# Graph attention on one core: two of eight heads turned on VectorE and regrouped by DMA, and the value product in blocks of two key tiles

### What is the reference?

```python
B, N, D, H = 8, 1024, 256, 8;  DK = D // H
q, k, v = (x @ W.T + b for each of the three), reshaped to (b, H, n, DK)
logits = einsum('bhqd,bhkd->bhqk', q, k) / sqrt(DK)
logits = logits + log(clip(adj, 1e-8, None))[:, None, :, :]
attn = softmax(logits, axis=-1)
out = einsum('bhqk,bhkd->bhqd', attn, v).transpose(0, 2, 1, 3).reshape(b, n, d)
out = out @ Wo.T + bo
return layer_norm(x + out, gamma, beta)
```

### What does the change do?

Heads 4 and 5 are "turned": their four units of a pair have no TensorE transposes and no copy out of PSUM. VectorE transposes their probabilities in 32x32 blocks, SBUF to SBUF, into `turned_probs`, and 16 transfers of 128 KB a pair put each block of 32 partitions where it belongs in `probs_T[1]`; the value product reads those two heads by strides. The 16 units run in another order, with the turned ones at steps 0, 3, 6 and 9. All of the first quad is done after step 11. The value product of each quad now comes in four blocks of two key tiles, at steps 12 to 15 and at steps 3 to 6 of the next pair. Of the 24 bank copies that a pair has left, VectorE makes four and ScalarE twenty (before: 32 copies, 13 and 19). The adjacency is clipped and logged in place in three slots; Q and K are stored by depth, and their loads are three transfers per group of heads and four and two per pair. GpSimd now does the layer norm ahead of the second clip, the bias of x and the second `widen`. Left out below: names, the counters of the semaphores, the loads of Q and K, and the same renaming of x's two halves.

```diff
-LOG_STEPS = (11, 14)
+LOG_NEXT_STEP = 9
+LOG_STEP = 2
+ADJ_SLOTS = 3
...
+ORDER = ((4, 0), (0, 0), (1, 0), (5, 0), (2, 0), (3, 0), (4, 1), (0, 1),
+         (1, 1), (5, 1), (2, 1), (3, 1), (6, 0), (7, 0), (6, 1), (7, 1))
+TURNED_HEADS = (4, 5)
+TURNED_UNITS = QT * len(TURNED_HEADS)
+EARLY = 6
...
+QUAD_FIRST = (0, 12)
+QUAD_LAST = (11, 15)
+SECOND_TILE = 6
+PV_PREV = {3: (0, 1), 4: (2, 3), 5: (4, 5), 6: (6, 7)}
+PV_CUR = {11: (), 12: (0, 1), 13: (2, 3), 14: (4, 5), 15: (6, 7)}
+INV_STEPS = (13, 2)
+NORM_STEPS = (0, 7)
+OUT_STEPS = (8, 10)
...
+PROJ_STEPS = (0, 6, 9)
...
+VECTOR_TAKES_A = (12, 13, 14, 15)
...
-PV_STEPS = {1: (0,), 2: (1,), 3: (2,), 4: (3, 4), 5: (5,), 6: (6,), 7: (7,)}
-INV_STEP = 5
-OUT_STEP = 10
-PROJ_STEPS = (6, 8, 15)
...
-SCALAR_TAKES_A = (0, 7, 9)
...
-def unit(j):
-    return 2 * (j // 4) + j % 2, (j % 4) // 2
...
+def bank_uses(g):
+    has_prev, has_cur, projecting = g > 0, g < PAIRS, g < PAIRS - PPB
+    order = []
+    for j in range(UNITS):
+        if has_cur and not turned(j):
+            order.append(("a", j))
+        if j == INV_STEPS[1] and has_prev:
+            order.append(("inv", 1))
+        if j == INV_STEPS[0] and has_cur:
+            order.append(("inv", 0))
+        if j in OUT_STEPS and has_prev:
+            order.append(("out", OUT_STEPS.index(j)))
+        if j in PROJ_STEPS and projecting:
+            order.append(("proj", PROJ_STEPS.index(j)))
+        if has_cur and not turned(j):
+            order.append(("b", j))
+    return order
...
+def evacuator(item):
+    return "vector" if item[0] == "a" and item[1] in VECTOR_TAKES_A else "scalar"
...
+        turned_probs = sb("turned_probs", [P, GROUPS, len(TURNED_HEADS), KT, QT, DK])
...
-        adj_in = [sb(f"adj_in{t}", [P, N]) for t in range(QT)]
-        log_adj = [sb(f"log_adj{t}", [P, N]) for t in range(QT)]
+        adj_log = [sb(f"adj_log{s}", [P, N]) for s in range(ADJ_SLOTS)]
...
+            def regroup(g, i):
+                if i == 0:
+                    if g > 0:
+                        sp.wait_ge(pv_done, QUADS * g)
+                    sp.wait_ge(turned_ready, TURNED_UNITS * (g + 1))
+                placed = probs_T[1][:, 0:len(TURNED_HEADS)].rearrange("p h k q -> p (h k q)").rearrange(
+                    "p (i n) -> p i n", i=GROUPS)
+                for gr in range(GROUPS):
+                    sp.dma_start(placed[gr * DK:(gr + 1) * DK, i, :],
+                                 turned_probs[i * DK:(i + 1) * DK, gr].rearrange("p h k t r -> p (h k t r)")
+                                 ).then_inc(regrouped, 16)
...
+                regroup(g, 0)
+                if 2 * g + 3 < QT * PAIRS:
+                    sp.wait_ge(logits_ready, UNITS * g + 14)
+                    load_adj(2 * g + 3)
...
+                    if quad == 1:
+                        pe.wait_ge(regrouped, REGROUPS * (g + 1))
...
                 for hh in range(QH):
+                    if quad * QH + hh in TURNED_HEADS:
+                        probs = probs_T[quad][:, 0:len(TURNED_HEADS)].rearrange("p h k q -> p (h k q)").rearrange(
+                            "p (i h k t r) -> p h k t i r", i=GROUPS, h=len(TURNED_HEADS), k=KT, t=QT)[:, hh, kt]
+                    else:
+                        probs = probs_T[quad][:, hh, kt, :]
                     mm = nc.tensor.matmul(attn[hh * DK:(hh + 1) * DK, 0:PAIR],
                                           v_sb[:, quad, kt, hh * DK:(hh + 1) * DK],
-                                          probs_T[quad][:, hh, kt, :], start=(kt == 0), stop=(kt == KT - 1))
+                                          probs, start=(kt == 0), stop=(kt == KT - 1))
...
+                    if has_cur and not turned(j):
                         pe.wait_ge(probs_ready, UNITS * g + j + 1)
-                        free(("a", j))
+                        ring_free(g, ("a", j))
                         transposes(g, j, 0)
-                    for kt in PV_STEPS.get(j % HALF, ()):
-                        if j < HALF and has_prev:
+                    if has_prev:
+                        for kt in PV_PREV.get(j, ()):
                             values(g - 1, b - 1 if i == 0 else b, 1, kt)
-                        if j >= HALF and has_cur:
+                    if has_cur:
+                        for kt in PV_CUR.get(j, ()):
                             values(g, b, 0, kt)
...
+            def turn(g, j):
+                head, t = unit(j)
+                dve.wait_ge(probs_ready, UNITS * g + j + 1)
+                if j == 0 and g > 0:
+                    dve.wait_ge(regrouped, REGROUPS * g)
+                nc.vector.transpose(turned_probs[:, :, TURNED_HEADS.index(head), :, t, :].rearrange("p g k r -> p k g r"),
+                                    neg_logits[j % LSLOTS][:].rearrange("p (k g r) -> p k g r", k=KT, g=GROUPS)
+                                    ).then_inc(turned_ready, 1)
...
+                        if turned(j):
+                            turn(g, j)
...
-                    clip(g + 1)
+                    clip(QT * (g + 1))
                 if has_cur:
                     widen(g, 0)
+                if has_prev:
+                    layer_norm(g - 1, g == 1)
+                if has_next:
+                    clip(QT * (g + 1) + 1)
                 if has_cur:
                     pool.wait_ge(x_loaded, 16 * (g + 1))
                     nc.gpsimd.tensor_tensor(x_bo[:], x_bo[:], bo_row[:].unsqueeze(1).broadcast_to([P, QT, D]),
                                             ALU.add).then_inc(x_bo_ready, 1)
                     widen(g, 1)
```

More of the change, by code:

```diff
@@ L55 @@
+EARLY = 6
[8 more added lines that the diff above has]
+PROJ_STEPS = (0, 6, 9)
 OUTS_PAIR = len(PROJ_STEPS)
-SPLIT_STEP = 3
+SPLIT_STEP = 12
 assert OUTS_PAIR * PPB == OUTS * HALVES
-RING = 3
[L63 to L72, removed]
@@ L99, in bank_of, with unit, quad_of, turned @@
-def bank_of(use):
-    return USES.index(use) % RING
+RESID_STEPS = (9, 11)
+STATS_STEPS = (10, 12)
+VECTOR_TAKES_A = (12, 13, 14, 15)
+def unit(j):
+    return ORDER[j]
+def quad_of(j):
+    return ORDER[j][0] // QH
+def turned(j):
+    return unit(j)[0] in TURNED_HEADS
+RING = 3
+def bank_uses(g):
[15 more added lines that the diff above has]
+    return order
@@ new lines, in evacuator, with evacuated @@
+def evacuator(item):
+    return "vector" if item[0] == "a" and item[1] in VECTOR_TAKES_A else "scalar"
+RING_ORDER = [(g, item) for g in range(PAIRS + 1) for item in bank_uses(g)]
+PLACE = {entry: n for n, entry in enumerate(RING_ORDER)}
+EVACS = {"vector": [0], "scalar": [0]}
+for _g, _item in RING_ORDER:
+    for _engine, _counts in EVACS.items():
+        _counts.append(_counts[-1] + (_item[0] in "ab" and evacuator(_item) == _engine))
+def evacuated(g, item, engine):
+    return EVACS[engine][PLACE[g, item] + 1]
@@ L131, in graph_attention @@
         k_stack = sb("k_stack", [P, H, N], F32R)
-        q_stack = [sb(f"q_stack{q}", [P, QH, PAIR], F32R) for q in range(QUADS)]
+        q_early = sb("q_early", [P, EARLY, PAIR], F32R)
+        q_late = sb("q_late", [P, H - EARLY, PAIR], F32R)
         v_sb = sb("v_sb", [P, QUADS, KT, P])
@@ L187, in graph_attention @@
         stored = [sem(f"stored{s}") for s in range(2)]
-        k_loaded = [sem(f"k_loaded{i}") for i in range(H // 2)]
-        q_loaded = [sem(f"q_loaded{q}") for q in range(QUADS)]
+        k_loaded = [sem(f"k_loaded_{n}") for n in ("0123", "45", "67")]
+        q_loaded = [sem(f"q_loaded_{n}") for n in ("early", "late")]
         v_loaded = [sem(f"v_loaded{q}") for q in range(QUADS)]
-        adj_loaded = [sem(f"adj_loaded{t}") for t in range(QT)]
+        adj_loaded = [sem(f"adj_loaded{s}") for s in range(ADJ_SLOTS)]
         x_loaded = sem("x_loaded")
@@ L202, in graph_attention @@
         scalar_evac = sem("scalar_evac")
+        turned_ready = sem("turned_ready")
+        regrouped = sem("regrouped")
         inv_ready = sem("inv_ready")
@@ L222, in over_pairs, with straight_units, turned_units @@
             body(PAIRS, B, 0, True, False, False, False)
+        def straight_units(g, j):
+            return (UNITS - TURNED_UNITS) * g + sum(not turned(x) for x in range(j + 1))
+        def turned_units(g, j):
+            return TURNED_UNITS * g + sum(turned(x) for x in range(j + 1))
+        REGROUPS = 16 * GROUPS * GROUPS
         block = ctx.enter_context(nc.Block())
@@ L246, in _, with load_k, q_rows, load_q_early @@
             sp.dma_start(wo[:], woT.rearrange("(c p) n -> p c n", p=P)).then_inc(consts_in, 16)
[L248 to L262, removed]
+            def load_k(heads, b):
+                first, count = ((0, 4), (4, 2), (6, 2))[heads]
+                rows = (k_dram[first // QH * 2 * P:(first // QH + 1) * 2 * P, b * N:(b + 1) * N]
+                        .rearrange("(p h) t -> p h t", h=QH)[:, first % QH:first % QH + count, :])
+                stack = k_stack[:, first:first + count, :].bitcast(F32)
+                sp.dma_start(stack[0:QUARTER], rows).then_inc(k_loaded[heads], 16)
```

(141 more changed lines are left out.)

171 lines of the change are left out of this document (84 added, 87 removed).

### What did one profiled run look like?

How to read it: one execution, slowest core, us unless ns; L and a number is a source line. 1 busy time by engine, 2 the same in 40 slices (tenths; PEclk the granted TensorE clock), 3 DMA queues, 4 the chain that set the end, 5 groups by cost and what they waited for, 6 DMA issues and landing times.

```text
span 1293.8 us, 26904 instructions
## 1 busy us (share of the span) xinstructions
PE 1258.2 (97%) x10368; PEld 881.2 (68%) x10368; DVE 1033.0 (80%) x1876; ACT 1056.8 (82%) x1844; POOL 433.1 (33%) x359
## 2 busy tenths in 40 slices
PE   5899999999999999999999999999999999999996
PEld 5667677666767667667676776767677676666663
DVE  4788888888787888878888788888878888788883
ACT  3788888888888888888888888888888888888983
POOL 1223123443233442243442234432334422334424
PEclk9799999999999999999999999999999999999999
DMA  8833384334742367423663327543366333742210
GB/s 269 235 105 116 112 200 155 115 106 146 209 144 82 123 165 201 132 96 110 183 193 123 107 94 203 163 133 118 101 178 188 115 107 117 194 123 81 83 34 25
DMA packets 119741, 177.39 MB, mean 137 GB/s; under 512 B 10560, under 2 KB 82752, under 8 KB 119616
## 3 DMA queue, kind: packets, MB, share of 16 engines
q1 hardware_dynamic: 119616, 175.68, 46.1%
HBM read 126.36 MB, written 49.28 MB: 136 GB/s over the span
## 4 chain that ended last, share of the span: by engine, by line
PE 94%; DVE 2%; DMA 1%; ACT 1%; SPq 1%; POOL 0%; issue 0%; POOLq 0%; ACTq 0%; DVEq 0%
PE ring L495 37%; PE attn L515 22%; PE score L459 18%; PE ring L402 7%; PE ring L534 5%; PE ring L413 3%; PE ring L525 2%; DVE proj_out L724 1%; ACT proj_out L622 1%; PE proj L402 1%; DMA k_stack<-k_parts 1%; DMA k_parts<-k_out 0%; DMA x_raw<-xT 0%; SPq L252 0%; DVE neg_logits L752 0%
## 5 line engine op out<-in xcount | busy, mean ns | idle before, releaser
L495 PE MATMUL ring<-ident,neg_logits 128*128 128x128 f32 x4096 | 627.0, 277 | 5.8 <-DVE proj_out L724 4.6
L752 DVE CUSTOM_DVE_ANT_0 neg_logits<-score,log_adj 128x1024 f32<-128x1024 f32 x512 | 620.6, 1214 | 10.0 <-PE score L459 8.9
L639 ACT ACTIVATE neg_logits<-neg_logits,neg_max 128x1024 f32<-128x1024 f32 x512 | 591.8, 1156 | 36.4 <-DVE neg_max L752 28.4
L495 PEld LDWEIGHTS ring<-ident,neg_logits 128*128 128x128 f32 x4096 | 483.7, 141 | 202.2 <-issue 70.8
L690 ACT COPY probs_T<-ring 128x512 f32<-128x512 f32 x608 | 344.7, 585 | 116.3 <-PE ring L495 108.6
L807 DVE COPY probs_T<-ring 128x512 f32<-128x512 f32 x416 | 287.3, 691 | 160.5 <-PE ring L495 152.2
L459 PE MATMUL score<-k_stack,q_stack 128*128 128x512 f32 x1024 | 366.4, 439 | 10.1 <-DMA q_stack<-q_parts 8.3
L515 PE MATMUL attn<-probs_T,v_sb 128*32 128x256 f32 x4096 | 312.9, 389 | 0.7 <-ACT probs_T L690 0.7
L853 POOL TENSOR_SCALAR adj_in<-adj_in 128x1024 f32<-128x1024 f32 x64 | 177.2, 2783 | 42.3 <-DMA adj_in<-adj 42.3
L892 POOL TENSOR_TENSOR x_bo<-x_bo,bo_row 128x512 f32<-128x512 f32 x32 | 41.0, 1280 | 411.7 <-DMA x_bo<-x 411.7
L459 PEld LDWEIGHTS score<-k_stack,q_stack 128*128 128x128 f32 x1024 | 155.7, 192 | 13.2 <-issue 8.9
(11 more groups left out here) (56 smaller groups left out, 757.7 us busy)
## 6 DMA issues: line engine op xcount, KB each, us to landing
adj_in<-adj SPq DMA_DIRECT2D x64, 512.0 KB, 4.5
k_stack<-k_parts SPq DMA_DIRECT2D x128, 256.0 KB, 5.1
q_stack<-q_parts SPq DMA_DIRECT2D x256, 128.0 KB, 2.9
k_parts<-proj_out SPq DMA_DIRECT2D x28, 512.0 KB, 2.7
q_parts<-proj_out SPq DMA_DIRECT2D x28, 512.0 KB, 2.7
x_raw<-xT SPq DMA_DIRECT2D x16, 512.0 KB, 4.2
x_bo<-x SPq DMA_DIRECT2D x32, 256.0 KB, 2.9
out<-normed SPq DMA_DIRECT2D x32, 256.0 KB, 2.9
```

The costliest lines, as they stand in the source:

```text
L495: mm = nc.tensor.transpose(bank[:, k * P:(k + 1) * P], neg_logits[j % LSLOTS][:, kt * P:(kt + 1) * P], ident[:])
L639: nc.scalar.activation(neg_logits[j % LSLOTS][:], neg_logits[j % LSLOTS][:], ACT.Exp, bias=neg_max[j % LSLOTS][:], scale=-1.0, accum_out=r ...
L752: nc.vector.tensor_tensor_reduce(neg_logits[j % LSLOTS][:], score[j % 2][:], log_adj[t][:], -1.0, NEVER, ALU.add, ALU.min, neg_max[j % LSL ...
```

### How fast was the old version?

| | before |
|---|---|
| median of three runs | 1294.94 us |
| profiled execution, and its span in the trace | 1295.61 us, 1293.8 us |
| TensorE busy, granted clock | 1258.2 us (97%), 0.99 of full |
| ScalarE busy | 1056.8 us (82%) |
| VectorE busy | 1033.0 us (80%) |
| GpSimd busy | 433.1 us (33%) |
| DMA | 177.39 MB, 137 GB/s; its packets took 46.1% of 16 engines' span |
| a 128 KB load of queries, from issue to landing | 2.9 us |

### What did the forecast say?

TensorE was taken as the bound at 39.0 us a pair; minus 3.5 and 1.7 gave 33.8, and with 2 us for waits 35.8. Saving 3.2 us over 32 pairs, 102 us, gave 1193 us, range 1155 to 1235.

### What happened to the run time?

The edit cost 16.8% of the run time.

The changed kernel takes 1512.76 us (median of four runs, 1509.71 to 1517.61) against 1295.72 us for the kernel before (four runs). The ratio is 1.1677, with a 95% interval of 1.1639 to 1.1716: 217 us slower, where 102 us faster was forecast.

A forecast was written before the change was run, and what follows sets the result against it.

The forecast's parts named there:

- 2 us a pair: Added to each pair's forecast time for waits between TensorE and ScalarE and for GpSimd's earlier layer norm.
- 32 transposes: TensorE's transposes removed from each pair, eight groups of four at 0.44 us, claimed to save 3.5 us.
- six switches into the value product: On TensorE, twelve single and two double key tiles (10.9 us) become eight doubles (9.2), saving 1.7 us a pair.
- 1.4 us was assumed: Price of each of VectorE's four turns a pair, put at two copies; VectorE would need 31.4 us a pair.
- the unlikely way to about 1305 us: Regrouped 2 MB land late and the second quad's product waits 5.5 us in every pair; slower given 0.04.
- forecast pair of 35.8 us: Forecast length of every pair after 2 us given back for waits, 3.2 us less than the 39.0 before.
- this mismatch: Uneven loads: steps 0 to 11 have 16 of ScalarE's 20 copies, steps 12 to 15 TensorE's whole first-quad product.

### Why was the prediction wrong?

**The measured outcome and its main cause.** The change made the kernel 217 us slower (1295.7 to 1512.8 us) although TensorE lost the work it was meant to lose. Two couplings between engines cost more than that. The forecast had nothing in its sum for the first and 2 us a pair for the second. One is the regrouping transfers: VectorE's first turn of a pair may not overwrite `turned_probs` before all 16 transfers of the last pair have landed, and everything else of VectorE's in-order program stands behind it. The other is the new order of small tasks, which leaves PSUM banks and the inverse sums waiting. Four times show how they share the loss. "Order mended" means that the projections' banks and the output projection's are emptied in the step that fills them, and that GpSimd does the layer norm last; "no transfers" leaves them and the waits for them out, and with them a part of the work:

| | order as changed | order mended |
|---|---|---|
| transfers in place | 1512.8 us | 1426.9 us |
| no transfers | 1412.4 us | 1260.8 us |

The transfers cost 100 us beside the changed order and 166 us beside the mended one; the order costs 86 us with the transfers and 152 us without. They overlap, since while the pair is long for one reason it hides the other, so the loss has no unique split. Both had to go before the kernel beat the old one. That the transfers are the larger rests on one difference, 1412.4 against 1426.9 us, each a single execution on its own chip, where four executions of the changed kernel spread by 8 us.

**The forecast of TensorE's work: three quarters of it came.** It said that 32 transposes and six switches into the value product would go, 5.2 us a pair, to 33.8 us. Without transfers and with the order mended, TensorE's busy time at full clock was 35.0 and 35.4 us in pairs with projections, and in pairs without it fell from 34.87 to 30.87 us: 3.6 to 4.0 us. So the work alone used up 1.2 to 1.6 of the 2 us that the forecast gave back for waits. In the changed kernel the lower clock then took some more: 1186.1 us busy in all, against 1144.5 us for the same number of instructions without transfers and with the order mended.

**The turn on VectorE: a little cheaper than said.** 1.4 us was assumed, 1.24 us measured. The Trainium skill, Vector Engine (DVE) Microarchitecture Reference, section 3.8, says that the 32x32 transpose sustains one element per cycle and lane; no run here shows the cycle, but the turn of 1024 elements per lane costs what VectorE's other passes over 128x1024 do (1.22 us for the split of x).

**The step that failed: "I give back 2 us a pair for waits".** It was a guess where rows and a dependency could be read, and it covered waits between TensorE and ScalarE and for GpSimd alone. Three things went beyond it.

- The regrouping. The sum put it at nothing. The forecast priced it beside the sum, and only as lateness for the value product at step 3, with 5.5 us in every pair, in place of the 2 given back, as the unlikely way to about 1305 us. The binding deadline is three steps earlier, the turn at step 0. At the seven batch ends VectorE waited 12.4 to 14.3 us each, mostly because the packets queued behind 4 MB of K, and leaving out the later K loads took 102 us off. The DMA share of 0.74 in the batch's last pair had been read, yet 2 MB more in the same stretch was not followed to what waits for it. Everywhere else some 16 us of serial issues on SyncE behind the last turn keep the transfers near their deadline, as the trace has it; no run tests it. With the order mended, the turn waited in all 31 pairs, 137 us in sum.
- The projections' banks. ScalarE and VectorE now empty them a step after TensorE fills them, and ScalarE does so behind a copy that itself waits for TensorE. With three banks in the ring TensorE stood 113.7 us. Moving both parts back into their own step alone gave 44 us, since other waits filled in. The line `j - 1 in PROJ_STEPS`, where the old kernel had `j in PROJ_STEPS`, was not read as a delay.
- GpSimd and the residual. The layer norm ahead of the second widen puts about 10.5 us of GpSimd between the variance and TensorE's broadcast. It was named in the forecast but got no price of its own. Moving it alone gave 11 us, hardly clear of the noise. Together with reading the output projection's bank one step earlier it was worth 127 us, once projections and transfers no longer hid it (1387.4 to 1260.8 us). The two were not separated.

**The clock.** The forecast kept it full. The batch end that was followed left TensorE idle for 13.7 us, after which it was granted 0.50 for the next 10 us, and the mean over the kernel fell from 0.991 to 0.907. It cost little beyond the waits that it came with. In six of the seven batches behind such a gap the first pair took 44.2 to 46.1 us, and without the transfers, with no gap ahead of it, 44.0 to 45.5 us; in those ten microseconds TensorE waited for others nearly half of the time. Only in the last batch, which has no projections, was the difference larger (37.4 against 35.0 us). Nor does it take a long gap: without transfers the mean was still 0.938.

**What remained of the forecast pair of 35.8 us.** Without transfers and with the order mended, ordinary pairs with projections took 35.6 and 36.8 us, near the forecast, partly by luck: TensorE had more work than said and waited less. But that kernel took 1260.8 us and not 1193, for three reasons the forecast left out. Pairs without projections gained only 0.4 us (34.9 to 34.5), though TensorE lost 4.0 us of work in them: ScalarE, with 16 of its 20 copies in steps 0 to 11, fills the chain there for 20 us, and TensorE's product of the first quad comes only behind it. The forecast had named this mismatch and had it in its 2 us. Batch ends took about 41 us as TensorE waited for the new K (34.3 us of such waits in eight places, the start among them; 0.4 us in the kernel before). And the start is slower: in the changed kernel the first turn comes at 53.1 us, where the first transposes had come at 39.3 us. The keys of heads 0 to 3 are one group there, and the second score waits 8.4 us for them.

### What carries over to other kernels?

When work moves from a busy engine to DMA, find the first instruction that waits for the transfer to finish, and that includes the one that reuses its source buffer. Compare its deadline with the whole serial train of issues and the fullest stretch of the DMA row, not with the landing time of a single transfer. A saving on the bounding engine counts only up to the next loop: list the loops across engines (bank filled, emptied, filled again; variance, GpSimd, broadcast) with their lengths before giving back a round figure for waits. And since waits hide one another, single edits under-report. Here three edits gave 155 us in sum when each was tried alone: the transfers left out, the projections' banks emptied in their own step, the layer norm moved to the end. The three together, with the output projection's bank emptied a step earlier as a fourth that was not tried alone, gave 252 us. Last, a saving on the bounding engine ends where the next engine's work is uneven over the steps, even if its sum over a pair fits.

### What did the runs show of the hardware?

- An issue of one 128 KB transfer held SyncE's queue for about 0.6 us (507 to 1232 ns in one batch), so 16 a pair are 10 us of a serial program. The same transfer landed in a median of 4.2 us, and in 14.4 us where K's loads were ahead of it; without those loads it landed within 4.7 us at the same place.
- After a wait of TensorE of 13.7 us in the middle of the kernel, the next 10 us ran at 0.50 of the clock. This cost little here: pairs with projections behind such a gap took 44.2 to 46.1 us, and 44.0 to 45.5 us where there was no gap.
- A turn of 128x1024 values in 32x32 blocks took VectorE 1.24 us, as long as its other passes over that size.
